# Deformable convolution: channel contraction split as 128 rows plus two 64-row tiles

## The edit

The 192 channels stand as 128 partitions plus a rest of 64. In `tC` the rest of token tile 0 lies in partitions 0 to 63 and that of token tile 1 in partitions 64 to 127 of one block; the weights of the rest stand twice, in both halves. The taps' products take a column part of both token tiles at a time: two matmuls with 128 rows, then two with 64 rows, in different row halves and PSUM banks. Four banks are used, two of them shared with `turn`, which waits for the copies out of them. The offsets' matmuls take 128 rows, with zeros in the second block's upper half. VectorE's layer norm is moved ahead of its wait for `sample`.

```diff
-        tC = p.sb("tC", [HC, 2, L])
-        tP = p.sb("tP", [HC, 2, PADW, PADW])
+        tC = p.sb("tC", [P, 3, P])
+        tP = p.sb("tP", [P, 2, PADW, PADW])
...
-        pC = p.ps("pC", [HC, 2, L])
+        pC = p.ps("pC", [P, 4, P])
...
+        def bank(q, t):
+
+            return (pM[t][:].rearrange("p a c -> p (a c)") if q % 2 else pK[t][:])[:, 0:QK]
...
-                nc.scalar.copy(tC[:], pC[:]).then_inc(s_tc, 1)
+                nc.scalar.copy(tC[:], pC[:, 0:3, :]).then_inc(s_tc, 1)
                 since(act, s_of, b)
-                nc.scalar.copy(tP[:, :, 1:1 + SIDE, 1:1 + SIDE], pC[:].rearrange("p h (y x) -> p h y x", y=SIDE)).then_inc(s_tp, 1)
+                for h, rows in enumerate((P, P // 2)):
+                    last = nc.scalar.copy(tP[0:rows, h, 1:1 + SIDE, 1:1 + SIDE],
+                                          pC[0:rows, 2 * h:2 * h + 2, :].rearrange("p a (y x) -> p (a y) x", x=SIDE))
+                last.then_inc(s_tp, 1)
...
-                for t in range(TPB):
-                    for q in range(4):
-                        act.wait_ge(s_k, 8 * b + 4 * t + q + 1)
+                for q in range(4):
+                    for t in range(TPB):
+                        act.wait_ge(s_k, 8 * b + 2 * q + t + 1)
                         if t == 0 and q == 0:
                             since(act, s_y, b)
-                        nc.scalar.copy(yk[:, t, q * QK:(q + 1) * QK], pK[q % 2][:, 0:QK]).then_inc(s_yk, 1)
+                        nc.scalar.copy(yk[:, t, q * QK:(q + 1) * QK], bank(q, t)).then_inc(s_yk, 1)
...
                 for t in range(TPB):
-                    for h in range(2):
-                        last = pe.transpose(pC[:, h, t * P:(t + 1) * P], tn[:, t, h * HC:(h + 1) * HC], k["ident"][:])
+                    pe.transpose(pC[:, t, :], tn[:, t, 0:P], k["ident"][:])
+                pe.transpose(pC[:, 2, :], tn[:, 1, C - P:C], k["ident"][:])
+                for t in range(TPB):
+                    last = pe.transpose(pC[0:C - P, 2 + t, :], tn[:, t, P:C], k["ident"][:])
                 last.then_inc(s_tt, 1)
...
-                for t in range(TPB):
-                    for q in range(4):
-                        since(pe, s_yk, 8 * b + 4 * t + q - 1)
-                        for h in range(2):
-                            last = pe.matmul(pK[q % 2][:, 0:QK], tC[:, h, t * P:(t + 1) * P], wd[:, h, q * QK:(q + 1) * QK],
-                                             start=h == 0, stop=h == 1)
-                        last.then_inc(s_k, 1)
+                for q in range(4):
+                    cols = slice(q * QK, (q + 1) * QK)
+                    if q > 1:
+                        pe.wait_ge(s_yk, 8 * b + 2 * q - 2)
+                    for t in range(TPB):
+                        pe.matmul(bank(q, t), tC[:, t, :], wd[:, 0, cols], start=True, stop=False)
+                    for t in range(TPB):
+                        rows = slice(t * P // 2, (t + 1) * P // 2)
+                        pe.matmul(bank(q, t), tC[rows, 2, :], wd[rows, 1, cols], start=False, stop=True).then_inc(s_k, 1)
 
             def turn(b):
+                pe.wait_ge(s_yk, 8 * b + 8)
...
             def sample(b):
-                pe.wait_ge(s_yk, 8 * b + 8)
...
+                if exists(b + 2, B):
+                    norm(b + 2, x)
                 v.wait_ge(s_y, b + 1)
                 v.tensor_tensor(y[:, ds(2 * b, 2), :], y3, bcast(pb[:], 1, TPB), ALU.add).then_inc(s_out, 1)
                 if exists(b + 1, B):
                     matrices(b + 1)
-                if exists(b + 2, B):
-                    norm(b + 2, x)
```

More of the change, by code:

```diff
@@ L1974, in program @@
             q = Pool(nc, conv, "conv")
-            cw = {"wom": q.sb("wom", [HC, 2, TAPS, OMP]), "bom": q.sb("bom", [P, 1]), "sum4": q.sb("sum4", [P, OM]), "wd": q.sb("wd", [HC, 2, TAPS * C]),
+            cw = {"wom": q.sb("wom", [P, 2, TAPS, OMP]), "bom": q.sb("bom", [P, 1]), "sum4": q.sb("sum4", [P, OM]), "wd": q.sb("wd", [P, 2, TAPS * C]),
                   "pb": q.sb("pb", [P, C]), "base": q.sb("base", [P, TPB, 2 * TAPS]), "grid": q.sb("grid", [P, SIDE])}
@@ L2016, in halves, with rest_once, rest_twice @@
     return np.ascontiguousarray(np.asarray(w).reshape(2, HC, -1).transpose(1, 0, 2))
+def rest_once(w):
+    w = np.asarray(w).reshape(C, -1)
+    return np.stack([w[0:P], np.pad(w[P:C], ((0, 2 * P - C), (0, 0)))], axis=1)
+def rest_twice(w):
+    w = np.asarray(w).reshape(C, -1)
+    return np.stack([w[0:P], np.tile(w[P:C], (2, 1))], axis=1)
 def rows(w):
@@ L2053, in layouts @@
     io.update({
-        "wom": np.pad(halves(om.transpose(1, 2, 3, 0).reshape(C, TAPS * OM)).reshape(HC, 2, TAPS, OM),
+        "wom": np.pad(rest_once(om.transpose(1, 2, 3, 0).reshape(C, TAPS * OM)).reshape(P, 2, TAPS, OM),
                       ((0, 0), (0, 0), (0, 0), (0, OMP - OM))),
@@ L2057, in layouts @@
         "sum4": np.tile(np.eye(OMP, dtype=np.float32)[:, :OM], (P // OMP, 1)),
-        "wd": halves(f["L1_conv_proj_w"].reshape(C, C, TAPS).transpose(1, 2, 0)),
+        "wd": rest_twice(f["L1_conv_proj_w"].reshape(C, C, TAPS).transpose(1, 2, 0)),
         "pb": rows(f["L1_conv_proj_b"]),
```

## The program it belongs to

```python
x = x + _L0_conv_ref(_ln_c(x), ...)                 # delta rule
t = t + _L0_ffn_ref(_ln_t(t), ...)                  # mixture of experts
x = x + _L1_conv_ref(_ln_c(x), ...)                 # the layer of the change
t = t + _L1_ffn_ref(_ln_t(t), ...)

def _L1_conv_ref(x, ...):                           # x: 8 x 192 x 16 x 16
    offset = jnp.clip(_conv(x, off_w, off_b), -4, 4)            # 18 channels
    mask = 2.0 * jax.nn.sigmoid(_conv(x, mask_w, mask_b))       # 9 channels
    # at each place and for each of 9 taps: bilinear sample of x at the moved
    # place, times the mask; then the 192 x 192 weights of that tap, summed
    y = _deform_conv(x, offset, mask, proj_w, proj_b)
    ...                                             # batch norm over all images, GELU
```

## Baseline

| | |
|---|---|
| median of three runs | 1309.79 us |
| the profiled execution, its span | 1307.08 us, 1305.4 us |
| TensorE matmul / weight load busy | 994.8 us (76%) / 780.7 us (60%) |
| VectorE / ScalarE / GpSimd busy | 612.4 / 403.9 / 160.3 us |
| L1170 sample, L1148 taps, L1160 turn, L1135 offsets: TensorE busy | 95.7, 94.8, 36.9, 20.8 us |
| granted TensorE clock, 700 to 940 us | 1.00 |

### Profiler output for the unedited kernel

One profiled execution on the slowest core, in us unless ns is written; L12 is line 12 of the kernel. 1 busy time (PEld: TensorE's weight loads), 2 busy tenths in 40 slices (PEclk: granted clock), 3 DMA queues, 4 the chain that ended last, 5 costly groups with the idle time before them and its releaser, 6 DMA issues. The chain is left out here.

```text
span 1305.4 us, 31977 instructions
## 1 busy us (share of the span) xinstructions
PE 994.8 (76%) x12650; PEld 780.7 (60%) x12651; DVE 612.4 (47%) x1344; ACT 403.9 (31%) x717; POOL 160.3 (12%) x178
## 2 busy tenths in 40 slices
PE   7847417776504999999759999999824289999997
PEld 5637416765402777777527777777723267777775
DVE  5644678996400232232244444443278544444433
ACT  3434326772100111111022222222221044555553
POOL 0000002442072100000041111100012000000000
PEclk9977757998555999999969999999955599999999
DMA  2111100003951110111010000000011000000000
GB/s 63 31 18 18 14 0 2 0 0 96 289 151 40 36 36 30 36 36 30 25 37 13 13 13 12 12 0 0 7 53 40 6 1 1 7 7 6 11 8 13
DMA packets 52229, 39.60 MB, mean 30 GB/s; under 512 B 31089, under 2 KB 47217, under 8 KB 51857
## 3 DMA queue, kind: packets, MB, share of 16 engines
q1 hardware_dynamic: 47186, 28.69, 8.3%
q0 software_dynamic: 4992, 10.23, 2.5%
HBM read 24.75 MB, written 12.58 MB: 29 GB/s over the span
## 5 line engine op out<-in xcount | busy, mean ns | idle before, releaser
L952 PE MATMUL et_pH<-ffn_wf,et_xT 96*128 x320 | 117.3, 511 | 3.8 <-DVE et_xT L992 0.6
L1665 PE MATMUL mx_pF<-mx_yC,all_w 97*128 97x256 f32 x384 | 97.6, 403 | 1.4 <-ACT mx_yC L1579 0.8
L1170 PE MATMUL dc_pY<-dc_yk,dc_sm 128*128 128x192 f32 x576 | 95.7, 328 | 0.7 <-ACT dc_sm L1109 0.7
L1170 PEld LDWEIGHTS dc_pY<-dc_yk,dc_sm 128*128 128x128 f32 x576 | 93.4, 190 | 3.8 <-issue 3.8
L1148 PE MATMUL dc_pK<-conv_wd,dc_tC 96*128 96x432 f32 x256 | 94.8, 529 | 0.0
L930 ACT ACTIVATE et_hid<-et_pH 128x768 f32<-128x768 f32 x40 | 32.4, 811 | 200.5 <-PE et_pH L952 200.5
L1880 DVE TENSOR_REDUCE mx_nmz<-mx_pS 128x8 f32<-128x2048 f32 x24 | 55.0, 2293 | 83.4 <-PE mx_pS L1710 83.3
L1000 DVE COPY et_ys<-et_pO 128x192 f32<-128x192 f32 x40 | 14.3, 358 | 157.7 <-PE et_pO L969 157.7
L1665 PEld LDWEIGHTS mx_pF<-mx_yC,all_w 97*128 97x128 f32 x384 | 73.3, 198 | 23.6 <-issue 8.8
L969 PEld LDWEIGHTS et_pO<-ffn_wp,et_hT 128*128 128x128 f32 x480 | 80.2, 190 | 11.7 <-issue 1.4
L952 PEld LDWEIGHTS et_pH<-ffn_wf,et_xT 96*128 96x128 f32 x320 | 59.3, 195 | 46.3 <-issue 15.7
(11 more groups left out here) (273 smaller groups left out, 1901.7 us busy)
## 6 DMA issues: line engine op xcount, KB each, us to landing
ffn_wf<-in_wf SPq DMA_DIRECT2D x8, 576.0 KB, 17.0
ffn_wp<-in_wp SPq DMA_DIRECT2D x8, 576.0 KB, 17.0
tokens_by_expert<-re_zero SPq DMA_DIRECT2D x1, 3840.0 KB, 14.7
et_xs<-tokens_by_expert SPq DMA_DIRECT2D x40, 96.0 KB, 1.9
outputs_by_expert<-et_ys POOLq DMA_DIRECT2D x40, 96.0 KB, 1.9
dp_xs<-in_x SPq DMA_DIRECT2D x8, 192.0 KB, 2.6
delta_V<-delta_Vt SPq DMA_DIRECT2D x96, 16.0 KB
out<-mx_yo SPq DMA_DIRECT2D x8, 192.0 KB, 2.1
```

The lines of the kernel that those rows point to most:

```text
L952: last = pe.matmul(pH[:, a, 0:HW], xT[x][:, h, :], f["wf"][:, h, ds(e, 1), a * HW:(a + 1) * HW].rearrange("p e c -> p (e c)"), start=h == ...
L1170: last = pe.matmul(y3[:, t, :], sm[:, q, t * P:(t + 1) * P], yk[:, q % 2, (q // 2) * C:(q // 2 + 1) * C], start=q == 0, stop=q == NK - 1)
L1665: last = pe.matmul(bank[:, a, :], w1[:, h, col + a * P:col + (a + 1) * P], yC[x][:, h, :], start=h == 0, stop=h == 1)
```

## Expected

The prediction took TensorE to bound the convolution. Savings of 21 us from the taps' products over eight images and 3 us from the removed gap over seven made 24 us, hence 1286 us, range 1279 to 1299.

## On the chip

Run time went down by 0.74%.

The kernel after takes 1302.78 us (median of 11 runs, 1295.68 to 1306.27), the kernel before 1312.03 us beside it (11 runs, 1304.97 to 1318.71): ratio 0.9926, interval 0.99 to 0.9952. That is faster by 9.25 us in the medians, where 24 us were forecast. The profiled execution took 1303.09 us.

A forecast was written before the change was run, and what follows sets the result against it.

The forecast's parts named there:

- the taps' products: Convolution on TensorE: 24 slots of 0.370 us plus 0.3 us, 9.2 us per image, 2.65 us less, 21 us over eight.
- moving VectorE's layer norm out of TensorE's way: Layer norm moves into VectorE's 13.95 us sampling wait, removing TensorE's 1.27 us gap; net 0.45 us per image, 3 us over seven.
- the pairs run side by side: Taps on TensorE: 16 matmuls per image become eight pairs in different row halves that overlap, giving 24 slots of 0.370 us.
- a third slot: Taps on TensorE: alternative where each two pairs overlap by one slot only, three slots instead of two, about 1298 us.
- going into and out of the 64-row tiles: Taps on TensorE: entering and leaving the tiles four times per image, estimated at 0.3 us.
- The wait that replaced the gap: Before turn: waiting for the last two copies out, 0.52 us each plus about 0.2 us signalling, starting at 752.65 against 753.11.
- The channel-major transposes hide ahead of the copies: Between taps and turn: four more transpose instructions hide in the wait for the copies.

## Afterwards

### Why the prediction was right in direction and too high in size

The forecast was 1286 us, 24 us less, of which 21 from the taps' products (two 64-row products side by side in one slot, the time of one 128-row instruction) and 3 from moving VectorE's layer norm out of TensorE's way. Measured were 1302.78 us against 1312.03 (ratio 0.9926, 0.99 to 0.9952): right in direction, outside the range of 1279 to 1299. Below, the stage is the convolution from the first image's taps to the batch norm, in one profiled execution; turn is TensorE's transposing of the sampling matrices.

**Main cause of the measured outcome: the layer norm, not the pairs.** Before, the channel-major transposes waited for the layer norm, which stood behind the sampling matrices on VectorE. With the layer norm moved alone the stage fell from 259.3 to 251.0 us and the kernel took 1305.51 us (ratio 0.9953, 0.9931 to 0.9976). The full change brought the stage to 250.0, one microsecond more; in the times of the whole kernel this difference is not resolved, as the intervals overlap. With the pairs alone, the layer norm where it was, the stage took 269.0 us and the kernel got slower, 1320.28 us (1.0067, 1.0042 to 1.0092): TensorE came to the wait earlier and waited 2.57 to 2.77 us in the images after the first instead of 1.06 to 1.27, and behind each of these waits its granted clock fell from full to half (0.50, the lower of its two levels) for some microseconds.

**That the pairs run side by side was right.** Two pairs take 0.92 us from start to the next group, of which 0.73 are two slots of 0.363 and the rest is the change of height. Nothing is left for a third slot.

**The term that was mis-sized: going into and out of the 64-row tiles.** It was put at 0.3 us per image, an estimate that no row bore out. It is 0.19 us for each change between 128 and 64 rows, eight per image, about 1.5 us. The weight load, which otherwise runs under the product before it, starts only after the products of the other height there: 0.81 us after the last load instead of 0.36. So the taps, from their start to the matmul behind them where nothing waits, fell from 11.68 to 10.27 us, 1.4 us and not the forecast 2.65: about 1.2 us per image or 10 us over eight. With four changes instead of eight and the same products, the taps took 9.58 us and the stage 242.6 (kernel 1298.41 us, 0.9902, 0.9867 to 0.9938). The Trainium skill's page "TensorEngine Tiling (Array Packing)" says under "Key Properties" that changing the tiling mode, unlike changing the tile, drains TensorE; the trace agrees that a change of height costs time, and the price here was 0.17 to 0.22 us each.

**The wait that replaced the gap was sized roughly right.** Turn was forecast to start 0.45 us earlier relative to the end of the taps, held by the last two copies out of the banks that it shares with the taps. That distance fell from 1.92 us to 1.26, 0.66 us. With the layer norm moved alone it was 0.44, so the copies take back 0.8 us of the 1.4 that the pairs save per image. This is why the pairs add only 0.53 us per image to what the layer norm gives (period 31.12 to 30.59 us). The channel-major transposes hide ahead of the copies, as forecast; there is one more of them per image, five instead of four, not four more.

**What the sum left out: the first image and the last.** The second image's layer norm stayed behind the first image's matrices. With shorter taps TensorE waited there 3.20 us instead of 1.69, so the pairs gained nothing; the clock fell to 0.50 in this execution, and turn took 6.64 us instead of 4.64: the first image lengthened by 2.65 us (33.11 to 35.76). With the pairs alone the same wait was followed by a full clock and the first image took 33.23 us, so about 2.5 us of this are the clock's and do not come in every execution. With that layer norm moved as well, the first image took 30.54 us at full clock, the stage 244.8 us and the kernel 1296.68 us (0.9896, 0.9858 to 0.9933). In the last image there is no layer norm to wait for, and turn now waits 1.02 us for the copies: it gained 0.4 us where the forecast had 2.65.

In the profiled executions six image periods thus gave 11.5 us (1.92 each where the forecast had 3.1), the last image 0.4, and the first took 2.65 back: 9.3 us in the stage, in agreement with the medians. The execution after is 1.3 us longer ahead of the stage and 3.9 us longer behind it. Ahead, 0.4 us are the first image's own transposes and offsets, the rest lies before the convolution. Behind, 1.7 us are the batch norm's second group of matmuls, 7.15 us instead of 5.47 at a granted clock of 0.76 instead of 1.00; over the six kernels the part behind ranges from 372.4 to 376.3 us without following the kernel's speed. What sets it was not tried.

### What to carry to other kernels

Ask of a faster engine what it will wait for next: here shorter products were worth less than nothing until the other engine's work was taken off the path (1320.28 us against 1310.78 before), and that reordering alone gave most of the gain in the stage (8.3 of 9.3 us). Two 64-row tiles side by side took one slot here, but each change of tile height had a price of its own, so put products of one height together, for instance in the order tall, short, short, tall. Apply a reordering to the steps ahead of the loop too, not only to the steady state, and price the first and the last image by themselves.

### What the runs showed of the hardware that was not expected

A change of tile height cost 0.17 to 0.22 us, and the next weight load was not hidden there (0.81 us between loads instead of 0.36). A wait of 2.57 to 3.80 us ahead of the channel-major transposes, in an otherwise full stream of matmuls, was followed in eight of nine cases by a granted clock of 0.50, and the next 36 transposes took 5.6 to 6.6 us instead of 4.6. It was not always so: with the pairs alone the first image's wait of 3.20 us was followed by 4.64 us at 1.00. Ahead of the batch norm's second group of matmuls a wait of 2.3 us was followed by it in three of the six kernels' executions (7.0 to 7.15 us instead of 5.47). Waits of 1.06 to 1.69 us ahead of the same transposes were never followed by it.
